# Weights at the points +-1 turned instead of multiplied out, and the last two pairs of a graph kernel written out anew

## What was changed

The weights at +-1 are now formed by VectorE, as sums and differences of the taps, and TensorE turns them; the weights at +-2 keep their products, but the second half of them comes later, after the first two products at the points. The operands of +-1/2 are formed later too. Two gate waves come earlier or use another bank. The loop ends one pair sooner, and the last pair is written out: its distances and gates stand in another order, other banks are used, and its network's first layer and that of the pair ahead take one unsplit float32 product. The diff, cut:

```diff
+        if v < 2:
+            return UNIT + g + (4 if v == 0 else 0)
         return (UNIT, DOUBLE, HALVED)[v // 2] + 2 * g + (1 if v % 2 == 0 else 0)
...
+        u_unit, u_half = ([tile[:, k, :].rearrange("o (i g) -> o i g", g=4) for k in range(2)]
+                          for tile in (hidden, amask))
+        parts_unit, parts_half = ([tile[:, k, :].rearrange("o (i g) -> o i g", g=4) for k in range(2)]
+                                  for tile in adjT)
...
-        mix = ((yT[:, P:3 * P], yT[:, 0:2 * P], yT[:, P:3 * P], yT[:, 0:2 * P]),
-               (yT[:, P:3 * P], u[:, 0:2 * P], mix_x1[:, 0:2 * P], mix_x1[:, 2 * P:4 * P]))
+        mix = (yT[:, 0:2 * P], u[:, 0:2 * P], mix_x1[:, 0:2 * P], mix_x1[:, 2 * P:4 * P])
         h_hi = sb("h_hi", [P, T], F32R)
         h_lo = sb("h_lo", [P, T], F32R)
+        h_plain = v_t[:].rearrange("c v j -> c (v j)")[:, 0:T]
...
+        def y_bank(n, piece):
+            if piece == WHOLE:
+                return A1 if n == PAIRS - 1 else GR
+            return (GR, CV)[piece[0]]
+        def agg_bank(n, piece):
+            if piece == WHOLE:
+                return GNH if n == PAIRS - 1 else A1
+            return (GNI, GZ)[piece[0]]
         def hidden_psum(piece, h):
             if piece == WHOLE:
                 return ps[:, DA + h, :]
-            return ps[:, DA + piece[0], h * N:(h + 1) * N]
+            return ps[:, ((GNH, GR), (DA, DB))[piece[0]][h], 0:N]
+        def out_bank(piece):
+            return A1 if piece == WHOLE else (GNI, GZ)[piece[0]]
...
         WAVES = [(DA, UNIT, 4), (CV, W16, 1), (DB, UNIT + 4, 4), (A1, DOUBLE, 4), (GZ, DOUBLE + 4, 4),
                  (GZ, HALVED, 4), (GR, HALVED + 4, 4), (GZ, GATE[FROM_X], 3), (GR, INF_TAPS, 4),
-                 (A1, GATE[FROM_NMP], 3), (GR, GATE[FROM_CONV], 3)]
+                 (A1, GATE[FROM_NMP], 3), (DA, GATE[FROM_CONV], 3)]
...
+            def agg_copy(n, piece=WHOLE):
+                cs = columns_of(piece)
+                act.wait_ge(agg_done, n)
+                act.activation(h_plain[:, cs], ps[:, agg_bank(n, piece), cs], ACT.Copy).then_inc(h_copied, 1)
...
+            copy_minus(0, 0)
             copy_rows(0)
-            copy_minus(0, 0)
             shift_x(0)
             shift_x(1)
+            copy_wave(4)
             first_conv_out(2)
             v_first(0, 2)
+            copy_minus(0, 1)
             relu_msg(1)
...
-            agg_first(PAIRS - 1)
-            gin_relu(PAIRS - 1)
+            last = PAIRS - 1
+            conv_first(last)
+            exponential(last)
+            gate_hidden(last)
+            adj_off_diagonal(last)
+            act.wait_ge(xn_done, PAIRS)
+            act.activation(xn_hi[:], ps[:, CV, :], ACT.Copy).then_inc(xn_hi_ready, 1)
+            ln1_apply(last, last)
+            reset_gate(last)
+            update_gate(last)
+            agg_copy(last)
+            ln2_apply(last - 2, last)
...
             for k in range(BP):
-                agg_first(PAIRS + k, HALVES[k])
+                agg_copy(PAIRS + k, HALVES[k])
...
             taps = conv2_nat[:, :, 0:16].rearrange("o i (g b) -> o i g b", b=4)
             dve.wait_ge(conv2_loaded, 16)
-            dve.scalar_tensor_tensor(tap_even, taps[:, :, :, 2], 0.25, taps[:, :, :, 0], ALU.mult, ALU.add)
-            dve.scalar_tensor_tensor(tap_odd, taps[:, :, :, 3], 0.25, taps[:, :, :, 1],
-                                     ALU.mult, ALU.add).then_inc(tap_terms, 1)
+            dve.tensor_tensor(parts_unit[0], taps[:, :, :, 2], taps[:, :, :, 0], ALU.add)
+            dve.tensor_tensor(parts_unit[1], taps[:, :, :, 3], taps[:, :, :, 1], ALU.add).then_inc(tap_terms, 1)
             dve.wait_ge(conv1_hi_ready, 1)
             dve.tensor_tensor(conv1_lo[:], ps[:, GZ, 0:P], conv1_hi[:].bitcast(F32), ALU.subtract)\
                 .then_inc(conv1_split, 1)
+            dve.wait_ge(tap_terms, 1)
+            dve.tensor_tensor(u_unit[0], parts_unit[0], parts_unit[1], ALU.subtract).then_inc(u_ready, 1)
             split_x(0)
             dve.wait_ge(cols_ready, 1)
             bn = cols[:, 0:8].rearrange("c (n k) -> c n k", n=2)
             dve.tensor_scalar(bn_t[:], bn[:, :, 0], BN_EPS, None, ALU.add).then_inc(bn_var, 1)
-            split_wave(0)
+            dve.tensor_tensor(u_unit[1], parts_unit[0], parts_unit[1], ALU.add).then_inc(u_ready, 1)
...
+            split_x(2)
+            dve.scalar_tensor_tensor(parts_half[0], taps[:, :, :, 2], 0.25, taps[:, :, :, 0], ALU.mult, ALU.add)
+            dve.scalar_tensor_tensor(parts_half[1], taps[:, :, :, 3], 0.25, taps[:, :, :, 1],
+                                     ALU.mult, ALU.add).then_inc(tap_terms, 1)
+            conv_pair(0, 0)
+            dve.wait_ge(tap_terms, 2)
+            for k, alpha in enumerate((-0.5, 0.5)):
+                ins = dve.scalar_tensor_tensor(u_half[k], parts_half[1], alpha, parts_half[0], ALU.mult, ALU.add)
+            ins.then_inc(u_ready, 1)
             split_wave(4)
-            split_x(2)
             v_other(0, 2)
...
+            last = PAIRS - 1
+            conv_second(last)
+            state_out(last - 1)
+            ln2_tiles(last - 1)
+            ins = ln1_tiles(last)
+            mask(last)
+            join_halves(last, BOTH_SLOTS, ins)
+            adj_diagonal(last)
+            dve.wait_ge(xn_hi_ready, PAIRS)
+            dve.tensor_tensor(xn_lo[:], ps[:, CV, :], xn_hi[:].bitcast(F32), ALU.subtract).then_inc(xn_ready, 1)
+            new_gate(last)
...
+                    elif UNIT <= block_ < UNIT + 8:
+                        natural = u_unit[(block_ - UNIT) // 4][:, :, (block_ - UNIT) % 4]
                     elif HALVED <= block_ < HALVED + 8:
-                        natural = u_nat[(block_ - HALVED) % 2][:, :, (block_ - HALVED) // 2]
+                        natural = u_half[(block_ - HALVED) % 2][:, :, (block_ - HALVED) // 2]
...
-                if piece == WHOLE:
+                bank = agg_bank(n, piece)
+                if bank == A1:
                     if head(i + 1) is not None:
                         pe.wait_ge(x_ready, head(i + 1) + 1)
                     elif i >= 1:
                         pe.wait_ge(y2_ready, i)
-                else:
-                    pe.wait_ge(y2_ready, PAIRS - 1)
-                    pe.wait_ge(conv_added, QUADS)
-                batch_products(piece, bank_of(piece, A1, (CV, A1)), x1, adjT[i % 2]).then_inc(agg_done, 1)
-
-            def gin_hidden(n, i, piece=WHOLE):
-                cs = columns_of(piece)
+                batch_products(piece, bank, x1, adjT[i % 2]).then_inc(agg_done, 1)
...
+            def plain_hidden(n, h, piece=WHOLE):
+                pe.wait_ge(h_copied, n - PAIRS + 2)
+                pe.matmul(hidden_psum(piece, h), gin1[:, h * P:(h + 1) * P], h_plain[:, columns_of(piece)],
+                          start=True, stop=True).then_inc((hidden0_done, hidden1_done)[h], 1)
...
-            pe.wait_ge(conv2_loaded, 16)
-            pe.wait_ge(mix_ready, 1)
-            mix_wave(0, 0, (0, 1)).then_inc(w_turned, 1)
+            pe.wait_ge(u_ready, 1)
+            turn_wave(0)
...
-            mix_wave(2, 0, (2,))
+            pe.wait_ge(u_ready, 2)
+            turn_wave(2)
             first_conv(1)
-            mix_wave(2, 0, (3,)).then_inc(w_turned, 1)
-            pe.wait_ge(mix_ready, 2)
-            mix_wave(3, 1, (0, 1)).then_inc(w_turned, 1)
-            pe.wait_ge(msgse_ready, 1)
-            mix_wave(4, 1, (2, 3)).then_inc(w_turned, 1)
+            pe.wait_ge(mix_ready, 1)
+            mix_wave(3, (0, 1))
             messages(0)
             point_minus(0, 0)
             turn_x(2)
+            point_plus(0, 0)
             turn_lr(0)
-            point_plus(0, 0)
+            pe.wait_ge(msgse_ready, 1)
+            mix_wave(4, (2, 3))
             first_conv(2)
             messages(1)
             point_minus(0, 1)
-            pe.wait_ge(u_ready, 1)
+            pe.wait_ge(u_ready, 3)
...
                     turn_wave(8)
+                    pe.wait_ge(ih_loaded, 16)
+                    pe.wait_ge(x_ready, AHEAD + 1)
+                    turn_wave(9)
                 if even:
                     point_plus(q, 2)
                 neighbours(i)
-                if 1 <= i < PAIRS - 1:
+                if i >= 1:
                     aggregate(i, i - 1)
                 if i == 0:
-                    pe.wait_ge(ih_loaded, 16)
-                    pe.wait_ge(x_ready, AHEAD + 1)
-                    turn_wave(9)
-                    pe.wait_ge(w_split, 9)
+                    pe.wait_ge(amask_ready, 1)
+                    pe.wait_ge(adj_diag_ready, 1)
+                    pe.wait_ge(adj_off_ready, 1)
                     turn_wave(10)
                 if even:
                     point_infinite(q)
                 if i == 0:
-                    pe.wait_ge(w_split, 11)
+                    pe.wait_ge(w_split, wave_of(INF_TAPS))
                 x_reset_gate(i)
                 if ahead is not None:
```

(140 more changed lines are left out.)

50 lines of the change are left out of this document (21 added, 29 removed).

## What the kernel has to compute

```python
h = relu(bn1(conv1d(xT, conv1_w)))              # 1 tap
x_conv = relu(bn2(conv1d(h, conv2_w, pad=8)) + xT).T   # 17 taps
s = x @ w_se.T + b_se
A = exp(-pairwise_square_distance(s))           # times a mask, which is adj here
x_nmp = A*adj @ relu(x @ w_msg.T + b_msg)
gi = [x_conv, x_nmp] @ w_ih.T + b_ih
gh = x @ w_hh.T + b_hh
r, z = sigmoid(gi_r + gh_r), sigmoid(gi_z + gh_z)
y = x + (1 - z) * tanh(gi_n + r * gh_n) + z * x
x1 = layernorm(y)
g = relu(((1 + eps) * x1 + adj @ x1) @ W1 + b1) @ W2 + b2
out = layernorm(x1 + g)
```

## Baseline

| | |
|---|---|
| time, median of 3 runs | 451.47 us (449.47 to 451.96) |
| the profiled execution's own time | 454.43 us |
| its span in the profile | 452.4 us |
| TensorE busy | 420.7 us, 93% |
| weight loads (they overlap the products) | 372.2 us, 82% |
| VectorE busy | 336.7 us, 74% |
| ScalarE busy | 268.6 us, 59% |
| GpSimd busy | 122.2 us, 27% |
| mean granted TensorE clock | 0.976 |
| TensorE's share of the chain that ended last | 74% |

### Profiler output for the unedited kernel

How to read it: one execution, slowest core, us unless ns; L and a number is a source line. 1 busy time by engine, 2 the same in 40 slices (tenths; PEclk the granted TensorE clock), 3 DMA queues, 4 the chain that set the end, 5 groups by cost and what they waited for, 6 DMA issues and landing times.

```text
span 452.4 us, 7340 instructions
## 1 busy us (share of the span) xinstructions
PE 420.7 (93%) x2540; PEld 372.2 (82%) x2540; DVE 336.7 (74%) x738; ACT 268.6 (59%) x505; POOL 122.2 (27%) x313
## 2 busy tenths in 40 slices
PE   8989889999999999999999999999999999996782
PEld 7989779897989798988898798979889788985561
DVE  5657957687878978697878886896969787855534
ACT  2456465566676567566766667566756656554433
POOL 5032022141406032331414050512314151504033
PEclk9999989999999999999999999999999999996967
DMA  7500102020102001010202020010201010000001
GB/s 220 188 23 28 44 3 69 1 70 25 71 23 70 25 25 70 24 52 20 71 24 72 23 71 25 24 48 0 71 0 49 23 49 25 1 25 1 23 0 46
DMA packets 14921, 19.47 MB, mean 43 GB/s; under 512 B 1011, under 2 KB 10630, under 8 KB 14758
## 3 DMA queue, kind: packets, MB, share of 16 engines
q1 hardware_dynamic: 14590, 17.77, 11.6%
q10 hardware_dynamic: 168, 1.12, 0.7%
q0 software_dynamic: 128, 0.13, 0.4%
HBM read 14.82 MB, written 4.19 MB: 42 GB/s over the span
## 4 chain that ended last, share of the span: by engine, by line
PE 74%; DVE 11%; ACT 5%; POOL 4%; issue 4%; DMA 1%; ACTq 1%; DVEq 0%; POOLq 0%
PE ps L1145 12%; PE ps L1147 12%; PE ps L1146 12%; PE ps L1358 11%; PE ps L1325 4%; POOL d L519 3%; PE ps L1225 3%; PE ps L1415 3%; PE ps L1314 2%; PE ps L1375 2%; PE ps L1405 2%; PE ps L1241 2%; PE ps L1407 2%; PE ps L1285 2%; PE ps L1406 2%
## 5 line engine op out<-in xcount | busy, mean ns | idle before, releaser
L1145 PE MATMUL ps<-v_hi,w_hi 128*128 128x256 f32 x272 | 82.7, 304 | 0.8 <-ACT ghn L623 0.6
L519 POOL TENSOR_TENSOR d<-xT,n_t 128x512 f32<-128x512 f32 x15 | 22.9, 1525 | 210.5 <-ACT n_t L636 210.5
L1146 PE MATMUL ps<-v_lo,w_hi 128*128 128x256 f32 x272 | 78.0, 287 | 0.0
L1147 PE MATMUL ps<-v_hi,w_lo 128*128 128x256 f32 x272 | 77.9, 286 | 0.0
L1145 PEld LDWEIGHTS ps<-v_hi,w_hi 128*128 128x128 f32 x272 | 52.0, 191 | 4.1 <-DVE v_lo L844 3.3
L1146 PEld LDWEIGHTS ps<-v_lo,w_hi 128*128 128x128 f32 x272 | 52.0, 191 | 0.5
L1147 PEld LDWEIGHTS ps<-v_hi,w_lo 128*128 128x128 f32 x272 | 51.9, 191 | 0.0
L872 DVE SCALAR_TENSOR_TENSOR yc<-m_pm,ls,yc 128x512 f32<-128x512 f32 x48 | 34.8, 765 | 0.1
L1415 PE MATMUL ps<-gin,hidden 128*128 128x128 f32 x256 | 33.1, 285 | 0.8 <-ACT hidden L657 0.8
L926 DVE SCALAR_TENSOR_TENSOR u<-r_t,ghn 128x512 f32<-128x512 f32 x16 | 11.1, 692 | 30.3 <-ACT r_t L628 30.3
L1415 PEld LDWEIGHTS ps<-gin,hidden 128*128 128x128 f32 x256 | 31.6, 200 | 1.9 <-ACT hidden L657 1.8
(11 more groups left out here) (179 smaller groups left out, 1116.0 us busy)
## 6 DMA issues: line engine op xcount, KB each, us to landing
adj_nat<-in_adj_dram SPq DMA_DIRECT2D x16, 512.0 KB, 3.2
x_nat<-in_x_dram SPq DMA_DIRECT2D x16, 256.0 KB, 2.7
out_dram<-late SPq DMA_DIRECT2D x15, 256.0 KB, 2.1
late<-in_L_gnn_conv_w_dram ACTq DMA_DIRECT2D x1, 1088.0 KB, 5.5
ih_nat<-in_L_gnn_w_ih_dram SPq DMA_DIRECT2D x1, 384.0 KB, 8.7
gin<-in_L_gnn_W_dram SPq DMA_DIRECT2D x2, 128.0 KB, 6.1
out_dram<-late SPq DMA_DIRECT2D x2, 128.0 KB, 1.7
hh_nat<-in_L_gnn_w_hh_dram SPq DMA_DIRECT2D x1, 192.0 KB, 8.5
```

Of the source, the lines that this page charges most:

```text
L519: pool.tensor_tensor(d[:], xT[i % T_RING][:], n_t[:], ALU.subtract).then_inc(d_ready, 1)
L1145: pe.matmul(dst, w_hi[:, block_, :], moving_hi, start=start, stop=False)
L1146: pe.matmul(dst, w_hi[:, block_, :], moving_lo, start=False, stop=False)
L1147: return pe.matmul(dst, w_lo[:, block_, :], moving_hi, start=False, stop=stop)
```

## Forecast, written ahead of the run

TensorE, busy 93% of the span, was taken to bound the kernel, except in the last two pairs, where it waits for a serial chain. 3.5 + 5 + 4.5 = 13 us off 451.5 us gave 438.5 us, range 432.5 to 445.

## On the chip

The kernel now needs 3.3% less time.

The changed kernel takes 436.17 us (433.77 to 437.04, 4 runs) where the kernel before takes 450.95 us (449.47 to 451.96, 4 runs): a ratio of 0.9666, 95% interval 0.9617 to 0.9715, or 14.8 us less.

What follows compares the result with a forecast made beforehand.

Steps and rivals of the forecast that it cites:

- The start: Ahead of the loop: turns replace the +-1 products, TensorE loses 6.7 us of work, of which 3.5 us reaches the loop.
- The last pair's gates: End: distances and gates fill TensorE's wait for the last pair's state and should keep its clock up; 5 us gained.
- Behind the last gate: End: own banks and one unsplit product lift the halves' aggregation's wait for the pair ahead and drop a copy; 4.5 us.
- One detail: Start: the first point product waits for the split of its input instead of for the weights; no separate size.
- The strongest other side: VectorE limits the start, low clock loses 5 us; end stalls on ScalarE's queue, gains only 2: 454 us; slower 0.03.
- the 0.70 us of the prediction: Start: VectorE's time for one instruction of the size that forms the four +-1 operands, put at 0.70 us.

## Review

### Why the prediction was right

The forecast was 438.5 us, in a range of 432.5 to 445, from three terms; the kernel came to 436.17 us from 450.95. The main cause is the end: with the new last two pairs alone the kernel took 442.04 us beside 453.81 for the kernel before, 11.8 us of the gain, and the start and a new order in the loop bring the rest.

- *The start, put at 3.5 us.* TensorE loses 6.7 us of products, VectorE gets operands to form, and about half was taken to reach the loop. The first step of a pair's new gate, on VectorE, marks how far a kernel has come; that of the first pair comes 4.84 us earlier in the two traces (58.99 to 54.15 us). It takes the turns for this, the new order of the waves alone does not do it: with the products for +-1 put back and the order kept, the first gate stood at 58.79 us, 0.2 us earlier than before, and the kernel took 440.32 us beside 453.81. What the turns bring without the new order was not tried. The reason for the loss between 6.7 and 4.8 us was named rightly, VectorE as the next limit. Two waits for it are 1.0 of the 1.9 us: the first turns start 0.4 us later than the products did, and the first messages wait 0.6 us, until VectorE has formed the second wave's low part (17.42 us). The rest was not resolved, but it lies ahead of the messages: from there to the first gate it is 36.6 us, with the products put back 36.5 us. One detail was wrong: the first messages wait, not the first point product, and not for the input.
- *The loop, not forecast.* From the second to the 14th new gate every kernel with the old VectorE order took 297.1 us and every one with the new order 295.4 to 295.7 us, 1.4 to 1.7 us less. In every other iteration the change moves VectorE's subtraction for the pair ahead before the convolution's last sum, and the low part of the convolution's output ahead of the next quad's differences. The kernel before with the new last pairs alone, and the changed kernel with the products put back, differ behind the first pair in these two moves only, and take 297.08 and 295.64 us. Which of the two it is was not tried. Before, TensorE sat idle 6.6 us in eight places ahead of the network's first layer; after, in none, but most of that idle time is found again ahead of the turns of the state, and how the gain of a quarter of a microsecond in every other pair comes out of it was not resolved. The prediction does not mention these lines of the diff.
- *The last pair's gates, put at 5 us.* The time from the 14th to the last new gate fell by 5.55 us. Distances and gates fill TensorE's wait for the state, which fell from 2.30 to 0.26 us, and the clock, forecast to stay up, did: 1.00 from 400 to 420 us, where it had been 0.66 from 410 to 420 us. With 20 turns of the identity put into this wait of the old end, and its order unchanged, 2.2 us came back here. The other 3.4 us are the order, by subtraction. The new end alone brought 5.0 us; the 0.5 us that it lacks lie between the 14th and the 15th gate (24.79 us, with VectorE's new order in the loop 24.3), and so go with that order.
- *Behind the last gate, put at 4.5 us.* This is the mis-sized term: it fell by 7.36 us (27.92 to 20.56). The prediction priced only the way to the halves' aggregation, by the wait there, which own banks and an unsplit product were to lift, and a copy. That way fell by 4.25 us, near the 4.5, but this is luck in good part: the wait itself was 0.98 us, 1.8 us are the sixteen records of the network's second layer at the full clock (2.02 instead of 3.78 us), and 1.5 us lie ahead of them, in the unsplit first layer and the order. The second fall of the clock, 0.66 from 430 to 440 us, was not counted; 15 more turns of the identity in the old end won back 2.4 us here. Nor were the 3.1 us behind the aggregation: the halves' residuals had also waited for the output of the pair ahead, because both shared one buffer, and VectorE sat idle 3.09 us ahead of the first of them. With this wait and the aggregation's put back, 2.3 us returned. With the first layer in three split products again the kernel took 438.55 us, the changed kernel beside it 436.21 us, partly through the same clock, so these numbers overlap and do not add up.
- *The strongest other side*, VectorE limiting the start so that the idle TensorE loses its clock, happened in small, behind the first gate: TensorE is idle 2.86 us ahead of the second pair's turn at 59.31 us (before 1.68 us), and the turns and products up to 65 us run at 1.2 GHz (a product of 256 columns each 0.21 us, then 0.12). By the second gate 1.03 us of the start's gain is gone, which leaves 3.8 us. But the clock fell there in the kernel before too (products of 0.21 us from 66.7 to 68.6 us), and in a second execution of the changed kernel it fell later after the same idle time, and 4.5 us were left at the second gate (78.88 us against 83.36 before). It was far from the 5 us that it would have taken.

The sum of the terms was 13 us; the traces show 18.4, the medians 14.8. The profiled execution of the kernel before was a long one, 3.5 us above its median, at a mean granted clock of 0.976; the kernel's runs take longer the lower this clock is (450.37 us at 0.987, 456.91 at 0.971), but which of its rows were longer than usual was not resolved. Terms sized as the traces show them, and taken off the 451.5 us of the forecast, would have given 433.1 us. That 438.5 came within 2.3 us is so in part luck: one term was too small, one was missing, and the trace that the terms were read from was longer than the median that they were taken off.

### What to carry to other kernels

Where a schedule runs out of neighbouring work, write its last rounds out by hand: put the products that need nothing new into TensorE's waits, and give the last pieces buffers of their own. When products with fixed small matrices stand on the path ahead of everything, look whether an engine that idles there can form the operand, and price that engine's next stretch too. Read a stretch's granted clock before pricing its products: here about a third of the end's gain was clock (4.1 us of 11.8 us).

### What the runs showed of the hardware

- An idle TensorE can cost twice. After 2.3 us without a product the old end's turns took 1.12 us for four, where they took 0.66 us one pair sooner and 0.66 us with 20 filler turns ahead of them. The Trainium skill, "TensorE: Matmul & The Clock Gate", Part 1, says that the clock's ratio is set "based on how busy the PE has been recently"; the rows agree: 0.66 over the window with the waits, 1.00 over the same window with the filler. The length of the idle time alone does not tell it: after 2.86 us without a product, the four turns took 1.11 us in one execution of the changed kernel and 0.66 us in another.
- The filler also narrowed the spread: four runs within 449.53 to 450.28 us, where the kernel before ranged from 450.37 to 456.91 us beside them, with mean granted clocks of 0.989 to 0.991 and of 0.971 to 0.987.
- The changed start hangs on the landing of the taps. With the taps first used at 6.28, 6.37 and 6.68 us the first gate stood at 54.15, 54.27 and 54.55 us. With two waits of the old end put back they were first used at 7.01 us, the clock of the window from 10 to 20 us was 0.83 instead of 1.00, and the first gate stood at 55.93 us. In the old start it moved little: first used at 6.21 and 6.84 us, first gate at 58.99 and 59.12 us.
- Reading the taps costs VectorE more than their size says: 1.09 us for 128x512 sums of values that lie apart, 0.69 us for the same sum of packed ones. The Trainium skill, "Vector Engine (DVE) Microarchitecture Reference", section 5.2, states that a stream keeps its full rate only in runs of at least two adjacent words; the trace agrees. By the 0.70 us of the prediction the two first operands were 0.8 us too cheap.
